# First self-attention computed sequence by sequence: 128x64 score tiles, halved transposes, products in two row groups

## The edit

Of the 128x128 scores of a tile only the two 64x64 blocks of its own sequences are computed now: per head eight matmuls with 64 stationary and 64 moving columns, whose outputs go in turn to partitions 0 to 63 and 64 to 127 (two column tiles of TensorE). The scores of a head fill 256 columns instead of 512, and mask, maximum, exponential and normalisation work on 256. Two transposes per head turn four sequences each, instead of four. The product with the values is eight matmuls per head with 64 rows each, in turn on rows 0 to 63 and 64 to 127; those of even sequences go to one bank, those of odd ones to another. VectorE copies the even half to zaT and ScalarE the odd half, with a semaphore of its own.

```diff
--- before.py
+++ after.py
@@ -268,11 +268,11 @@
         a_maxed = sem("a_maxed")
         a_exped = sem("a_exped")
         a_normed = sem("a_normed")
-        a_summed = sem("a_summed")
         a_turned = sem("a_turned")
         paT_ready = sem("paT_ready")
         a_mixed = sem("a_mixed")
         zaT_ready = sem("zaT_ready")
+        zaT_odd = sem("zaT_odd")
         a_out = sem("a_out")
         a_added = sem("a_added")
 
@@ -380,7 +380,7 @@
         maxb = sb("maxb", [P, TT, HB])
         sumb = sb("sumb", [P, TT, HB])
         ident_b = sb("ident_b", [P, P], BF16)
-        causal_b = sb("causal_b", [P, P], BF16)
+        causal_b = sb("causal_b", [P, S], BF16)
         masks_ready = sem("masks_ready")
 
         wb_loaded = sem("wb_loaded")
@@ -805,11 +805,13 @@
 
                             pe.wait_ge(ka_ready, 2 * n + u + 1)
                             pe.wait_ge(qa_ready, 2 * n + u + 1)
-                            pe.matmul(bank[6 + u], ident_b[:], causal_b[:].unsqueeze(1).broadcast_to([P, TT, P]),
+                            pe.matmul(bank[6 + u][:, 0:TT * S], ident_b[:], causal_b[:].unsqueeze(1).broadcast_to([P, TT, S]),
                                       start=True, stop=False, skip_group_check=True)
-                            for t in range(TT):
-                                mm = pe.matmul(bank[6 + u][:, t * P:(t + 1) * P], qaT[:, u, t * P:(t + 1) * P],
-                                               kaT[:, u, t * P:(t + 1) * P], start=False, stop=True, skip_group_check=True)
+                            for g in range(TT):
+                                for p in range(2):
+                                    at = (g // 2 * 2 + p) * P + g % 2 * S
+                                    mm = pe.matmul(bank[6 + u][p * S:(p + 1) * S, g * S:(g + 1) * S], qaT[:, u, at:at + S],
+                                                   kaT[:, u, at:at + S], start=False, stop=True, skip_group_check=True)
                             mm.then_inc(a_scored, 1)
                         def values(t):
                             for c in range(DC):
@@ -821,8 +823,8 @@
 
                         def turn(u):
                             pe.wait_ge(a_normed, 2 * n + u + 1)
-                            for t in range(TT):
-                                mm = pe.transpose(bank[3 * u][:, t * P:(t + 1) * P], pa[:, u, t, :], ident)
+                            for h in range(2):
+                                mm = pe.transpose(bank[3 * u][:, h * P:(h + 1) * P], pa[:, u, h, :], ident)
                             mm.then_inc(a_turned, 1)
 
                         values(0)
@@ -836,11 +838,15 @@
                             for t in range(TT):
                                 if u == 0 and t % 2 == 0:
                                     pe.wait_ge(va_ready, 2 * n + t // 2 + 1)
-                                mm = pe.matmul(bank[1 + 3 * u][:, t * P:(t + 1) * P], va[:, t, u * HDA:(u + 1) * HDA],
-                                               paT[:, u, t, :], start=True, stop=True)
+                                for b in range(2):
+                                    own = slice(b * S, (b + 1) * S)
+                                    out = (bank[1 + 3 * u][:, t * S:(t + 1) * S], bank[3 * u][:, (TT + t) * S:(TT + t + 1) * S])[b]
+                                    mm = pe.matmul(out, va[own, t, u * HDA:(u + 1) * HDA], paT[own, u, t // 2, t % 2 * S:(t % 2 + 1) * S],
+                                                   start=True, stop=True, skip_group_check=True)
                             mm.then_inc(a_mixed, 1)
                         for u in range(2):
                             pe.wait_ge(zaT_ready, 2 * n + u + 1)
+                            pe.wait_ge(zaT_odd, 2 * n + u + 1)
                             for t in range(TT):
                                 o = 6 * D + u * D
                                 mm = pe.matmul(bank[2 + 3 * (t // 2)][:, (t % 2) * D:(t % 2 + 1) * D],
@@ -1361,13 +1367,18 @@
                             act.activation(kaT[:, u, :], bank[3 * u], ACT.Copy).then_inc(ka_ready, 1)
                         for u in range(2):
                             act.wait_ge(a_maxed, 2 * n + u + 1)
-                            for t in range(TT):
-                                e = act.activation(pa[:, u, t, :], bank[6 + u][:, t * P:(t + 1) * P], ACT.Exp, bias=maxa[:, u, t:t + 1],
-                                                   scale=HDA ** -0.5, accum_out=suma[:, u, t:t + 1])
+                            for g in range(TT):
+                                e = act.activation(pa[:, u, g // 2, g % 2 * S:(g % 2 + 1) * S], bank[6 + u][:, g * S:(g + 1) * S], ACT.Exp,
+                                                   bias=maxa[:, u, g:g + 1], scale=HDA ** -0.5, accum_out=suma[:, u, g:g + 1])
                             e.then_inc(a_exped, 1)
                         for u in range(2):
                             act.wait_ge(a_turned, 2 * n + u + 1)
-                            act.activation(paT[:, u, :, :].rearrange("p t q -> p (t q)"), bank[3 * u], ACT.Copy).then_inc(paT_ready, 1)
+                            act.activation(paT[:, u, 0:2, :].rearrange("p h q -> p (h q)"), bank[3 * u][:, 0:2 * P], ACT.Copy)\
+                               .then_inc(paT_ready, 1)
+                        for u in range(2):
+                            act.wait_ge(a_mixed, 2 * n + u + 1)
+                            act.activation(zaT[:, u, :].rearrange("p (t b q) -> p t b q", t=TT, b=2)[:, :, 1, :],
+                                           bank[3 * u][:, 2 * P:].rearrange("p (t q) -> p t q", t=TT), ACT.Copy).then_inc(zaT_odd, 1)
 
             def router(r):
                 act.wait_ge(r_shifted, r * R1 + 1)
@@ -1674,7 +1685,8 @@
                 for i in range(1, TT, 2):
                     place_rows(1, i)
                 v.tensor_copy(ident_b[:], ident)
-                v.tensor_copy(causal_b[:], const("causal")).then_inc(masks_ready, 1)
+                v.tensor_copy(causal_b[0:S, :], const("causal")[0:S, 0:S])
+                v.tensor_copy(causal_b[S:P, :], const("causal")[S:P, S:P]).then_inc(masks_ready, 1)
 
             def l0_xattn():
                 v.wait_ge(plan_ready, 1)
@@ -1763,7 +1775,7 @@
                 chain(v.tensor_tensor(x[:, own, :], x[:, own, :], scratch[:, own, :], ALU.add))
 
             def l0_attn():
-                PER_PAIR = 2
+                PER_PAIR = 4
                 with v.Fori(0, HA // 4) as i:
                     began = chain.enter(i, 2 * PER_PAIR)
                     for k in range(2):
@@ -1773,19 +1785,19 @@
                             v.tensor_copy(qaT[:, u, :], bank[3 * u + 1]).then_inc(qa_ready, 1)
                         for u in range(2):
                             v.wait_ge(a_scored, 2 * n + u + 1)
-                            chain(v.tensor_reduce(maxa[:, u, :], bank[6 + u].rearrange("p (t k) -> p t k", t=TT), AX.X, ALU.max))
+                            chain(v.tensor_reduce(maxa[:, u, :], bank[6 + u][:, 0:TT * S].rearrange("p (t k) -> p t k", t=TT), AX.X, ALU.max))
                             v.tensor_scalar(maxa[:, u, :], maxa[:, u, :], -HDA ** -0.5, None, ALU.mult).then_inc(a_maxed, 1)
                         for u in range(2):
                             v.wait_ge(a_exped, 2 * n + u + 1)
-                            v.reciprocal(suma[:, u, :], suma[:, u, :]).then_inc(a_summed, 1)
-                            v.wait_ge(a_summed, 2 * n + u + 1)
-                            v.tensor_tensor(pa[:, u, :, :], pa[:, u, :, :],
-                                            suma[:, u, :].unsqueeze(2).broadcast_to([P, TT, P]), ALU.mult).then_inc(a_normed, 1)
+                            chain(v.reciprocal(suma[:, u, :], suma[:, u, :]))
+                            probs = pa[:, u, 0:2, :].rearrange("p h (b k) -> p (h b) k", b=2)
+                            v.tensor_tensor(probs, probs, suma[:, u, :].unsqueeze(2).broadcast_to([P, TT, S]), ALU.mult).then_inc(a_normed, 1)
                             v.wait_ge(va_projected, 2 * n + u + 1)
                             v.tensor_copy(va[:, 2 * u:2 * u + 2, :].rearrange("p t f -> p (t f)"), bank[2 + 3 * u]).then_inc(va_ready, 1)
                         for u in range(2):
                             v.wait_ge(a_mixed, 2 * n + u + 1)
-                            v.tensor_copy(zaT[:, u, :], bank[1 + 3 * u]).then_inc(zaT_ready, 1)
+                            v.tensor_copy(zaT[:, u, :].rearrange("p (t b q) -> p t b q", t=TT, b=2)[:, :, 0, :],
+                                          bank[1 + 3 * u][:, 0:TT * S].rearrange("p (t q) -> p t q", t=TT)).then_inc(zaT_ready, 1)
                         for j in range(2):
                             v.wait_ge(a_out, 2 * n + j + 1)
                             ins = v.tensor_tensor(x[:, 2 * j:2 * j + 2, :], x[:, 2 * j:2 * j + 2, :],
```

## The program it belongs to

```python
def _L0_attn_ref(x, W_K, W_Q, W_V, W_O):
    b, pos, d_model = x.shape            # 8, 64, 256
    k = jnp.einsum('ihd,bpd->biph', W_K, x)
    q = jnp.einsum('ihd,bpd->biph', W_Q, x)
    v = jnp.einsum('ihd,bpd->biph', W_V, x)
    scores = jnp.einsum('biph,biqh->biqp', k, q)
    mask = jnp.tril(jnp.ones((pos, pos), dtype=x.dtype))
    masked = scores * mask - jnp.float32(10000000000.0) * (1.0 - mask)
    attn = jax.nn.softmax(masked / jnp.sqrt(jnp.float32(d_head)), axis=-1)
    z = jnp.einsum('biqp,biph->biqh', attn, v)
    ...
    return jnp.einsum('df,bqf->bqd', W_O, z_flat)

x = x + _L0_attn_ref(_layernorm(x, axis=-1), ...)
```

## Baseline

| what | value |
|---|---|
| median of 3 runs | 946.98 us (946.27 to 947.96) |
| the profiled execution: its time / its span | 945.49 us / 943.7 us |
| PE busy over the span | 884.4 us (94%) |
| the attention passes, 187 to 204 us: PE busy | 17.00 of 17.00 us |
| same stretch: VectorE / ScalarE busy | 8.11 / 4.69 us |
| same stretch: granted clock of TensorE | 1.00 |

### Profiler output for the unedited kernel

One profiled execution on the slowest core, in us unless ns is written; L12 is line 12 of the kernel. 1 busy time (PEld: TensorE's weight loads), 2 busy tenths in 40 slices (PEclk: granted clock), 3 DMA queues, 4 the chain that ended last, 5 costly groups with the idle time before them and its releaser, 6 DMA issues.

```text
span 943.7 us, 27844 instructions
## 1 busy us (share of the span) xinstructions
PE 884.4 (94%) x11562; PEld 591.5 (63%) x11562; DVE 396.8 (42%) x877; ACT 445.3 (47%) x826; POOL 34.4 (4%) x56
## 2 busy tenths in 40 slices
PE   6899996999999799999999999999999997679998
PEld 4788884677767545566666665666666664555555
DVE  4667775455444633223232332323232331555444
ACT  2777772232223233665656656555556555342111
POOL 0111110000000000000000000000000000300000
PEclk9999997999999899999999999999999999689999
DMA  4333331111126000324342433324342424001321
GB/s 131 63 62 62 62 83 69 45 44 44 51 104 184 1 0 1 55 56 80 69 69 48 75 75 67 66 53 80 70 80 40 70 36 109 0 2 39 95 67 40
DMA packets 57707, 57.80 MB, mean 61 GB/s; under 512 B 13716, under 2 KB 53652, under 8 KB 56468
## 3 DMA queue, kind: packets, MB, share of 16 engines
q1 hardware_dynamic: 57620, 56.49, 26.6%
HBM read 41.95 MB, written 0.52 MB: 45 GB/s over the span
## 4 chain that ended last, share of the span: by engine, by line
PE 80%; ACT 5%; DVE 5%; DMA 4%; issue 3%; SPq 2%; DVEq 1%
PE banks L1044 10%; PE banks L985 8%; PE banks L1012 7%; PE banks L869 6%; PE banks L1059 6%; PE banks L800 6%; DMA qaT<-r_heads 3%; ACT wa L1430 3%; PE banks L846 3%; PE banks L817 3%; PE banks L876 3%; PE banks L752 2%; PE banks L926 2%; PE banks L694 2%; PE banks L703 2%
## 5 line engine op out<-in xcount | busy, mean ns | idle before, releaser
L1430 ACT ACTIVATE wa<-banks 128x1024 f32<-128x1024 f32 x192 | 186.1, 1021 | 130.9 <-PE banks L1044 130.9
L1044 PE MATMUL banks<-q1bd,k1n 32*128 32x256 f32 (+1 forms) x1664 | 118.7, 399 | 8.9 <-ACT wa L1430 5.3
L1012 PE MATMUL banks<-w,big 128*32 128x256 f32 x1664 | 109.6, 382 | 0.0
L985 PE MATMUL banks<-big,w 128*32 128x384 f32 (+1 forms) x1024 | 103.7, 524 | 0.0
L1059 PE MATMUL banks<-wa,big 128*32 128x128 f32 x3072 | 101.5, 273 | 0.0
L1059 PEld LDWEIGHTS banks<-wa,big 128*32 128x32 f32 x3072 | 87.5, 110 | 15.3 <-issue 1.0
L1044 PEld LDWEIGHTS banks<-q1bd,k1n 32*128 32x128 f32 (+1 forms) x1664 | 73.9, 180 | 33.2 <-ACT wa L1430 13.0
L1012 PEld LDWEIGHTS banks<-w,big 128*32 128x32 f32 x1664 | 50.2, 110 | 59.1 <-issue 38.6
L1820 DVE COPY big<-banks 128x256 f32<-128x256 f32 x100 | 42.4, 424 | 100.6 <-PE banks L1012 99.8
L869 PE MATMUL banks<-xnT,ffn_w 128*128 128x512 f32 x136 | 62.1, 610 | 0.0
L985 PEld LDWEIGHTS banks<-big,w 128*32 128x32 f32 x1024 | 27.0, 110 | 51.2 <-issue 51.2
(11 more groups left out here) (285 smaller groups left out, 1247.8 us busy)
## 6 DMA issues: line engine op xcount, KB each, us to landing
big<-in_ctxT SPq DMA_DIRECT2D x24, 384.0 KB, 4.5
qaT<-r_heads SPq DMA_DIRECT2D x96, 96.0 KB, 3.3
wa<-in_wa SPq DMA_DIRECT2D x8, 1024.0 KB, 4.8
ffn_w<-in_gu SPq DMA_DIRECT2D x17, 256.0 KB, 2.7
big<-in_ctxT SPq DMA_DIRECT2D x8, 512.0 KB, 4.6
qaT<-r_heads SPq DMA_DIRECT2D x28, 128.0 KB, 3.9
ctx_k<-in_ctxT SPq DMA_DIRECT2D x27, 128.0 KB, 2.0
ctx_v<-in_ctxT SPq DMA_DIRECT2D x26, 128.0 KB, 2.0
```

What stands on the lines that cost most here:

```text
L985: mm = pe.matmul(key_bank(n, m)[own, 0:w], w1[:, 1, c, m * P + q * QR:m * P + (q + 1) * QR], ctxc[j][:, :, c, :], start=(c == 0), stop=(c ...
L1012: mm = pe.matmul(value_bank(b, t)[own], ctxc[j][:, t - CHUNK[j], c, own], w1[:, 2, c, :], start=(c == 0), stop=(c == DC - 1), skip_group_c ...
L1044: mm = pe.matmul(bank[4 + q][0:keys, m * 256:(m + 1) * 256], k1n[j % 2][own, m, o:o + keys], q1bd[u][own, m, :, :].rearrange("p h q -> p ( ...
L1430: act.activation(p1_half(t, m)[0:keys, :], pair[2 + m][0:keys, :], ACT.Exp, scale=HD1 ** -0.5).then_inc(p1_ready, 1)
```

## Timing with the edit

The kernel needs nearly the same time, 0.35% less.

| kernel | time (us) | ratio to the kernel before |
|---|---|---|
| before | 946.58 median of 11 (945.02 to 947.96) | |
| after | 943.05 median of 11 (938.41 to 945.62) | 0.9965, 95% interval 0.9953 to 0.9977 |

A forecast was written before the change was run, and what follows sets the result against it. TensorE was taken to bound the changed stage; scores 0.74, transposes 0.5 and products 0.3, less a 0.2 us wait, gave 1.3 us a pass, 10.7 us in 8 passes. Predicted 936.5 us, range 930.5 to 942.5 us.

The forecast's parts named there:

- That TensorE bounds the stage: Changed attention stage: TensorE is always busy at full clock, so its saved time comes off the end until another wait appears.
- The products with the values: Attention pass: 32 records instead of 16, each still loading 128 stationary columns, take 1.54 us for 1.86 us, 0.3 us less.
- tiles of 32 rows and 128 columns: Basis for the pace of the products with the values: such tiles went at 19.9 us / 416 = 48 ns a record.
- The new wait for the second copy of the values: Before later products: that copy, 0.69 us after the last value projection, no longer hides behind shorter work; costs 0.2 us.
- The scores: Masks and scores of both heads: halved mask matmuls and short score records save 0.84 us less about 0.1 us, 0.74 us.
- 36 ns assumed: Pace of the short score records, taken from a 128x64 tile with 34 moving columns; sixteen take 0.58 us a head.
- The wait for the second head's queries: Between the heads' scores: queries are copied only at 227.33 us, about when the first head's scores finish; costs about 0.1 us.
- The transposes: Transposes of the probabilities in each pass: half of them go, saving about 0.5 us for both heads.
- softmax work of VectorE and ScalarE off the path: Attention pass: VectorE and ScalarE lose work too, but this was given no saving because they are off the path.
- The sum of 10.7 us: Whole saving: 0.74 + 0.5 + 0.3 - 0.2 = 1.3 us per pass, 10.7 us in 8 passes.

## Review

### Why the prediction was wrong

The main cause of the outcome, 943.05 us for 946.58 us: the changed attention pass became 0.49 us shorter (18.98 to 18.49 us), 3.9 us in its 8 passes, which are the measured 3.5 us. Half as many transposes brought 0.53 us a pass and the narrower scores 0.46 us, and 0.49 us of that went back: 0.26 us into the products with the values, whose records are twice as many at half the spacing and so save nothing, while a wait for a copy and a slow start came on top; 0.19 us into value projections that now follow narrow tiles; and 0.04 us into the output projection. 1.3 us a pass had been forecast.

**That TensorE bounds the stage** was right. Nearly all of the pass is still TensorE's in the chain of waits; two short waits, for a copy of queries and for one of values, were new.

**The products with the values, forecast 0.3 us shorter before any wait, were the step that failed by most.** The forecast sized a record with 64 rows and 128 stationary columns after tiles of 32 rows and 128 columns, at 48 ns. It takes 56 ns, and since a full-height record took 111 ns, twice as many at half of that save nothing: 0.89 us a head before, 0.90 us after. The pace goes by the stationary columns. With half of the moving columns left out the products of the stage took 16.0 us instead of 16.2 us; with half of the stationary columns the records came at 35 ns instead of 56 ns. The old form could not have come faster either: in another stage of the kernel before, full-height records with 128 stationary and only 64 moving columns came no faster than 111 ns (four started within 0.385 us). So moving half as many columns could not save anything, and 128 stationary columns have to be loaded twice as often. With the old full-height product put back into the changed kernel the pass went from 18.49 to 18.34 us, though that form waited 0.31 us for a copy.

The Trainium skill ("TensorE: Matmul & The Clock Gate", section "LDWEIGHTS (loading the stationary operand)") has the time of a load go by the number of columns and not of rows, columns / 1.2 in ns, which would be 107 ns for 128 columns. The full-height records at 111 ns agree with it. The half-height ones at 56 ns, which alternate between two row groups, fit it only if the loads of the two groups overlap; no run here shows that by itself.

**The new wait for the second copy of the values** was foreseen at 0.2 us and is 0.16 us: with that copy in two pieces the products took 1.96 us instead of 2.12 us, and the pass 18.33 us.

**The scores, forecast 0.74 us shorter, gave 0.46 us.** Their pace was nearly right: 0.61 us for 16 records is 38 ns, against 36 ns assumed. The wait for the second head's queries was there too, 0.14 us against 0.1 us; copying those queries in two halves took it to 0.04 us and the pass to 18.39 us. What was missing in the sum was the second head's mask matmul, behind the first head's narrow scores: 0.27 us instead of 0.11 us. Whether it is slow because it follows 128x64 tiles or because its operands are ready only just ahead of it stays open.

**Changes of the tile shape were not in the sum at all.** They show in three more places of the pass.

The value projections became 0.19 us longer with the same instructions. Their records in one pass of after (min, median and max ns, first and last start) show where:

```profile
L819 PE MATMUL banks<-wa,xnT x12: 379/379/483, 227.2 to 229.7; 128*128 128x256 f32 x12
```

The first record, right behind the narrow scores, took 483 ns among those of 379 ns. Its load and the record itself start together, at 227.21 us, and nothing in the program waits there. In the kernel before all twelve took 379 to 382 ns.

The output projection has the same: its first record took 483 ns behind the half-height products, and 382 ns at most once full-height products were put back, and the piece 3.65 us and 3.46 us. So a change of shape costs 0.19 us there. From before to after the piece grew by 0.04 us only, because in the kernel before TensorE lost 0.15 us there in another way, waiting for the copy of the first head's products.

The products lose about 0.1 us at their start, behind full-size transposes: without the wait for the copy they took 1.96 us for 1.86 us at the pace of before.

The run in which product shapes alternated within a head points the same way: it did less work than the changed kernel with the values in pieces, from which it was made, and took 0.97 us more a pass (19.30 against 18.33 us), some 0.21 us for each of seven changes, as an estimate from these rows. The Trainium skill says so in "TensorEngine Tiling (Array Packing)", section "Key Properties": "Changing tiling mode (not just tile) drains the TensorE"; the rows here agree with it and put about 0.1 to 0.21 us on a change. That it is a drain, and not another cost of the change, is the page's word; the rows show only its time.

**The transposes, forecast 0.5 us, gave 0.53 us, but not by themselves.** The forecast called the softmax work of VectorE and ScalarE off the path. With the transposes alone halved, and the softmax left at its full width, the pass went to 18.76 us, 0.21 us less and not 0.5 us, and TensorE's load waited 0.49 us for the second head's normalised probabilities. In the kernel before these were ready only 0.18 us before TensorE turned to their transposes. In the full change the softmax is narrower, VectorE's maximum and normalisation 0.42 us each instead of 0.69 us, and they are ready 0.68 us before (230.47 and 231.15 us). The prediction had the right number for the transposes and missed what it depended on.

**The size.** 942.5 us was the top of the range and 943.05 us was measured. The sum of 10.7 us had 6.8 us more than 8 x 0.49 = 3.9 us. Per pass, the products with their wait and the output projection were forecast at -0.1 us and measured at +0.30 us, the scores at -0.74 and -0.46 us, the value projections at 0 and +0.19 us: 0.40 + 0.28 + 0.19 = 0.87 us, less 0.03 us that the transposes gave beyond the forecast, is 0.84 us or 6.7 us in 8 passes. The products are the largest piece of it. By cause it is shared: the pace of their 32 records, 56 ns for 48 ns, is 0.26 us; the changes of tile shape are about 0.3 us (0.19 us at the value projections, about 0.1 us at the products, 0.04 us net at the output projection); and the slow second mask is 0.16 us. The rest are small terms in the pace of the scores and in the waits.

### What to carry to other kernels

Before splitting a product into array tiles, ask what paces its records: here a split that kept 128 stationary columns per load and halved what each load is used for doubled the loads and gained nothing, while halving the stationary columns took the records from 56 to 35 ns. Count the changes of tile shape too, and put matmuls of one shape next to each other: two such changes took 0.19 us each in every pass here, and a third about 0.1 us. A cost can also hide behind one that it replaces, as the 0.19 us of the output projection did behind a wait of 0.15 us; the difference of two pieces shows only 0.04 us. And work off the path may be only 0.2 us off it: before a saving on the bounding engine is taken in full, check when the operands become ready that it would then ask for sooner.

### What the runs showed of the hardware

For float32 records the pace went by stationary columns: 56 ns with 64 rows by 128 columns in alternating row groups, whether 64 or 32 columns moved; 35 ns with 64 rows by 64 columns; 38 ns with 128 rows by 64 columns in two column tiles. Full 128x128 records came at 111 ns with 128 moving columns, and with 64 moving columns no faster (four started within 0.385 us).

A change between tile shapes had a price of its own: the first full-size record behind 128x64 or 64x128 tiles was under way for 483 ns instead of 379 ns, with its load starting together with it, and its piece of the chain was 0.19 us longer; and a kernel that did less work, but alternated 64x128 and 64x64 tiles, was 0.97 us a pass slower. A record whose load had waited for a copy showed the same 483 ns in the kernel before, so the length of the record alone does not tell a change of shape from a late operand.
